# A gated feed-forward kernel: the gate by ScalarE's Silu in place of Tanh and a VectorE multiplication

**Profiler page.** How to read it: one execution, slowest core, us unless ns; L and a number is a source line. 1 busy time by engine, 2 the same in 40 slices (tenths; PEclk the granted TensorE clock), 3 DMA queues, 4 the chain that set the end, 5 groups by cost and what they waited for, 6 DMA issues and landing times.

```text
span 51.8 us, 1004 instructions; the slowest of 8 cores (50.8 to 51.8 us)
## 1 busy us (share of the span) xinstructions
PE 46.9 (90%) x242; PEld 28.7 (56%) x242; DVE 34.8 (67%) x76; ACT 22.5 (43%) x46; POOL 20.3 (39%) x50
## 2 busy tenths in 40 slices
PE   1997989799999999999999999999999999999700
PEld 1665798494575556152352454352377888888400
DVE  0000788699994799699899999994598997310420
ACT  0915884434529399284392527097440004002000
POOL 3798189930168924868000972009080000000000
PEclk9999999999999999999999999999999999999999
DMA  0196184799887200000000000000000000000042
GB/s 0 36 230 242 12 263 30 182 250 319 253 342 318 71 0 0 0 6 0 0 0 0 0 0 0 0 0 0 13 0 0 0 0 0 0 0 0 0 131 71
DMA packets 1753, 3.59 MB, mean 69 GB/s; under 512 B 202, under 2 KB 1098, under 8 KB 1620
## 3 DMA queue, kind: packets, MB, share of 16 engines
q1 hardware_dynamic: 1604, 3.46, 23.1%
q10 hardware_dynamic: 144, 0.07, 0.4%
HBM read 3.27 MB, written 0.26 MB: 68 GB/s over the span
## 4 chain that ended last, share of the span: by engine, by line
PE 77%; DMA 6%; ACT 5%; DVE 3%; issue 3%; DVEq 0%; ACTq 0%
PE psum L724 39%; PE psum L745 18%; DMA ctx<-ctx_in 6%; PE psum L683 3%; PE psum L694 3%; PE psum L739 2%; PE psum L790 2%; PE psum L767 2%; PE psum L690 2%; ACT ctxT L615 1%; ACT ctx_spare L612 1%; PE psum L732 1%; DVE probs L498 1%; ACT probs L628 1%; PE psum L810 1%
## 5 line engine op out<-in xcount | busy, mean ns | idle before, releaser
L724 PE MATMUL psum<-w,x2T 128*128 128x512 f32 (+2 forms) x48 | 21.5, 568 | 0.1
L724 PEld LDWEIGHTS psum<-w,x2T 128*128 128x128 f32 x48 | 8.0, 189 | 6.5 <-issue 5.7
L419 DVE SCALAR_TENSOR_TENSOR w<-words,psum 128x512 f32<-128x512 uint8 (+1 forms) x19 | 11.0, 622 | 0.8 <-PE psum L694 0.6
L745 PE MATMUL psum<-w_down,hiddenT 128*128 128x266 f32 (+1 forms) x40 | 9.5, 386 | 0.0
L745 PEld LDWEIGHTS psum<-w_down,hiddenT 128*128 128x128 f32 x40 | 7.3, 190 | 1.8 <-issue 0.7
L427 DVE SCALAR_TENSOR_TENSOR w_down<-down_words,psum 128x512 f32<-128x512 uint8 (+1 forms) x9 | 5.6, 684 | 1.4 <-PE psum L690 1.3
L580 ACT ACTIVATE pool_scales<-psum 128x512 f32<-128x512 f32 (+1 forms) x7 | 4.0, 573 | 5.4 <-PE psum L694 4.4
L276 POOL TENSOR_TENSOR w<-pool_words,pool_scales 128x512 f32<-128x512 bf16 (+1 forms) x5 | 5.5, 1102 | 2.0 <-ACT pool_scales L580 1.7
L363 DVE BATCH_NORM_STATS2 stats<-x 128x6 f32<-128x512 f32 x2 | 1.4, 694 | 6.3 <-DMA x<-x_in 5.3
L279 POOL TENSOR_TENSOR w_down<-pool_words,pool_scales 128x512 f32<-128x512 bf16 x2 | 2.3, 1170 | 5.2 <-ACT pool_scales L580 5.2
L675 PE MATMUL psum<-const-bfloat16-1.0 128*128 128x256 bf16 x14 | 3.1, 414 | 1.1 <-PEq L101 1.1
(11 more groups left out here) (120 smaller groups left out, 63.6 us busy)
## 6 DMA issues: line engine op xcount, KB each, us to landing
words<-words_in SPq DMA_DIRECT2D x2, 512.0 KB, 7.5
down_words<-down_in SPq DMA_DIRECT2D x1, 1024.0 KB, 10.6
words<-words_in SPq DMA_DIRECT2D x2, 176.0 KB, 2.6
ctx<-ctx_in SPq DMA_DIRECT2D x1, 256.0 KB, 3.3
x<-x_in SPq DMA_DIRECT2D x1, 256.0 KB, 3.7
table_words<-tables_in SPq DMA_DIRECT2D x1, 130.5 KB, 3.5
out<-y SPq DMA_DIRECT2D x1, 128.0 KB, 1.8
zq<-zeros_in SPq DMA_DIRECT2D x1, 88.0 KB, 5.0
```

The lines of the kernel that those rows point to most:

```text
L419: dve.scalar_tensor_tensor(out=w_gu[c][gu][:, t, 0:WIDTH[c]], in0=byte(words[c][:, gu, :], t), scalar=-CENTRE, in1=gather_bank(n)[:, 0:WID ...
L724: mm = pe.matmul(psum[:, acc_bank[c][gu], 0:width], x2T[:, t, :], w_gu[c][gu][:, t, 0:width], start=(t == 0), stop=(t == KT - 1), skip_gro ...
L745: return pe.matmul(down_ps[half][:, 0:width], hiddenT[:, i, :] if stationary is None else stationary, w_down[:, i, at:at + width], start=( ...
```

**Starting point.**

| what | value |
|---|---|
| time before, median of 2 runs | 53.17 us (53.16 to 53.18) |
| profiled execution, its own time | 53.33 us |
| its span, first to last instruction, slowest core (core 5) | 51.8 us (all cores 50.8 to 51.8) |
| granted TensorE clock, core 5 | 1.000 |
| TensorE matmuls busy | 46.9 us, 90% of the span |
| VectorE busy | 34.8 us, 67% |
| ScalarE busy | 22.5 us, 43% |
| GpSimd busy | 20.3 us, 39% |
| chain that ended last | TensorE 77%, DMA 6%, ScalarE 5%, VectorE 3%, issue 3% |

**Computes.**

```python
def ffn(x, ...):                       # x: rows after a layer norm, 512 wide; INTER = 1376
    Wg = dequant(gate_qweight, gate_scales, gate_qzeros, gate_g_idx)   # (w4 - (z4 + 1)) * scale
    Wu = dequant(up_qweight, up_scales, up_qzeros, up_g_idx)
    Wd = dequant(down_qweight, down_scales, down_qzeros, down_g_idx)
    h = silu(x @ Wg) * (x @ Wu)
    return h @ Wd

x = x + tanh(g_xattn[0]) * attention(ctx, ctx, layernorm(x))
x = x + tanh(g_ffn[0]) * ffn(layernorm(x), ...)
```

**Change tried.** ScalarE's gate becomes `silu(-rstd2 * g)` straight from PSUM, and writes the tile `gated`; VectorE's three `gate` instructions and the tile `tanh_g` are gone. GpSimd's factors change with it: `h_scale` is now `-rstd2 * tanh(g_ffn)`, and the separate halving of the tanh is gone. Silu isn't in the table loaded at the start, so a Silu of one column, placed behind the mean of x2, brings its table in before the real ones. The wait of the third gate for its buffer is now for `hidden_made`. The renaming of semaphores is left out below.

```diff
--- before.py
+++ after.py
@@ -163,14 +163,13 @@
         table_probe = sb("table_probe", [P, 1], F32)
         sums_wide = sb("sums_wide", [P, 2, 2, PACK, GI], F32)
         sum_left = sb("sum_left", [P, 3, P], F32)
-        tanh_g = sb("tanh_g", [P, 2, D], F32)
         gated = sb("gated", [P, 2, D], F32)
         hidden = sb("hidden", [P, DT, P], F32)
         hiddenT = sb("hiddenT", [P, DT, P], F32)
         last_hiddenT = sb("last_hiddenT", [P, P], F32)
         y = sb("y", [P, D], F32)
 
-        half_pow, veps1, score_scale, exp_bias, exp_sum, exp_inv, veps2, rstd2, tanh_scale, h_scale, tanh_half, ctx_mean, mean2 = (small[:, n:n + 1] for n in range(13))
+        half_pow, veps1, score_scale, exp_bias, exp_sum, exp_inv, veps2, rstd2, rstd2_neg, h_scale, ctx_mean, mean2 = (small[:, n:n + 1] for n in range(12))
 
         psum = stack.enter_context(nc.psum_tensor("psum", [P, 8, D], F32))
 
...
@@ -316,8 +315,6 @@
                 pool.tensor_copy(down_rows(n), four_times(high_half(source[:, GU_COLS:COLS]), GD)).then_inc(down_scales_placed, 1)
             left = scale_left[:, GU_COLS:COLS]
             pool.tensor_tensor(down_rows(2), four_times(left, GD), four_times(high_half(left), GD), ALU.subtract).then_inc(down_scales_placed, 1)
-            pool.wait_ge(tanhs_made, 1)
-            pool.tensor_scalar(tanh_half, tanhs[:, 1:2], 0.5, 0.0, ALU.mult, ALU.add).then_inc(tanh_halved, 1)
 
             pool.wait_ge(z_unpacked, 2)
             pool.tensor_scalar(z_float[:, :], z4[:, :], 1.0 - CENTRE, -1.0, ALU.add, ALU.mult).then_inc(zero_step, 1)
@@ -345,10 +342,9 @@
             pool.wait_ge(pool_ln2, 1)
             pool.tensor_tensor(rstd2, veps2, half_pow, ALU.pow).then_inc(pool_ln2, 1)
             pool.wait_ge(pool_ln2, 2)
-            pool.tensor_scalar(tanh_scale, rstd2, -0.5, 0.0, ALU.mult, ALU.add).then_inc(pool_ln2, 1)
-            pool.wait_ge(pool_ln2, 3)
-            pool.wait_ge(tanh_halved, 1)
-            pool.tensor_scalar(h_scale, rstd2, rstd2, tanh_half, ALU.mult, ALU.mult).then_inc(pool_ln2, 1)
+            pool.tensor_scalar(rstd2_neg, rstd2, -1.0, 0.0, ALU.mult, ALU.add).then_inc(pool_ln2, 1)
+            pool.wait_ge(tanhs_made, 1)
+            pool.tensor_scalar(h_scale, rstd2, tanhs[:, 1:2], -1.0, ALU.mult, ALU.mult).then_inc(pool_ln2, 1)
             form(2)
             pool.wait_ge(hot_down_made, 1)
             pool.tensor_copy(w_down[:, :, HOT:SECOND], hot_down[:, 0:DT, 0:GD]).then_inc(down_hot_made, 1)
@@ -432,12 +428,6 @@
                 dve.tensor_tensor(z_words[:, :], zq[:, 0, :], zq[:, 1, :], ALU.logical_shift_right).then_inc(z_unpacked, 1)
                 dve.wait_ge(z_unpacked, 1)
                 dve.tensor_scalar(z4[:, :], z_words[:, :], table_words[:, C_NIBBLE:C_NIBBLE + 1], None, ALU.bitwise_and).then_inc(z_unpacked, 1)
-
-            def gate(c):
-
-                dve.wait_ge(tanh_made, c + 1)
-                dve.scalar_tensor_tensor(out=gated[:, c % 2, 0:WIDTH[c]], in0=tanh_g[:, c % 2, 0:WIDTH[c]], scalar=1.0,
-                                         in1=psum[:, acc_bank[c][0], 0:WIDTH[c]], op0=ALU.add, op1=ALU.mult).then_inc(gated_made, 1)
 
             def form_hidden(c):
 
@@ -518,14 +508,12 @@
             unpack(words[1][:, 1, :], words_loaded[1])
             for n in (12, 13, 14):
                 weight(n)
-            gate(0)
             form_hidden(0)
             unpack(words[2][:, 0, :], words_loaded[2])
             for n in (16, 17, 18):
                 weight(n)
             down_one_hots()
             unpack(words[2][:, 1, :], words_loaded[2])
-            gate(1)
             for n in (20, 21, 22):
                 weight(n)
             form_hidden(1)
@@ -537,7 +525,6 @@
                 weight(n)
             for n in (28, 29, 30):
                 weight(n)
-            gate(2)
             form_hidden(2)
             for n in (32, 33, 34):
                 weight(n)
@@ -595,12 +582,12 @@
                 act.wait_ge(x2T_made, n + 1)
                 act.activation(x2T[:, n:n + tiles, :], x2T_bank[n].rearrange("p (t m) -> p t m", t=tiles), ACT.Copy).then_inc(x2T_copied, 1)
 
-            def gate_tanh(c):
+            def gate(c):
                 act.wait_ge(projected, 2 * c + 1)
-                act.wait_ge(pool_ln2, 4)
+                act.wait_ge(pool_ln2, 3)
                 if c >= 2:
-                    act.wait_ge(gated_made, c - 1)
-                act.activation(tanh_g[:, c % 2, 0:WIDTH[c]], psum[:, acc_bank[c][0], 0:WIDTH[c]], ACT.Tanh, scale=tanh_scale).then_inc(tanh_made, 1)
+                    act.wait_ge(hidden_made, c - 1)
+                act.activation(gated[:, c % 2, 0:WIDTH[c]], psum[:, acc_bank[c][0], 0:WIDTH[c]], ACT.Silu, scale=rstd2_neg).then_inc(gated_made, 1)
 
             def copy_hidden(c):
                 act.wait_ge(hidden_turned, c + 1)
@@ -631,6 +618,7 @@
             copy_x2T(1, 1)
             copy_x2T(2, 2)
             act.activation(mean2, mean2_ps, ACT.Identity, bias=moments[:, 0, 0:1]).then_inc(mean2_made, 1)
+            act.activation(table_probe[:, :], half_pow, ACT.Silu).then_inc(second_table, 1)
             copy_scales(0)
             centre_words(0)
             copy_two_tables(2, 1)
@@ -644,9 +632,9 @@
             act.activation(zero_table[:, :, :], zero_table_ps, ACT.Copy).then_inc(zeros_copied, 1)
             centre_words(2)
             copy_scales(2)
-            gate_tanh(0)
+            gate(0)
             copy_scales(3)
-            gate_tanh(1)
+            gate(1)
             centre_words(3)
             copy_hidden(0)
             copy_scales(4)
@@ -660,7 +648,7 @@
             copy_hidden(1)
             centre_words(6)
             copy_scales(6)
-            gate_tanh(2)
+            gate(2)
             copy_hidden(2)
             act.wait_ge(last_turned, 1)
             act.activation(last_hiddenT[:, :], last_turn_ps, ACT.Copy).then_inc(last_copied, 1)
```

More of the change, by code:

```diff
@@ L218, in build_program @@
         short_cols, long_cols = slice(LONG_COLS, GU_COLS), slice(0, LONG_COLS)
-        (first_table, x_loaded, ctx_loaded, tables_loaded, zeros_loaded, down_loaded, stored) = (sem(n) for n in (
-            "first_table", "x_loaded", "ctx_loaded", "tables_loaded", "zeros_loaded", "down_loaded", "stored"))
+        (first_table, second_table, x_loaded, ctx_loaded, tables_loaded, zeros_loaded, down_loaded, stored) = (sem(n) for n in (
+            "first_table", "second_table", "x_loaded", "ctx_loaded", "tables_loaded", "zeros_loaded", "down_loaded", "stored"))
         first_words_loaded = [sem("gate_words_loaded"), sem("up_words_loaded")]
@@ L239, in build_program @@
              "probs_made", "valued", "x2_made", "mean2_made", "x2T_made", "x2T_copied", "tanhs_made"))
[L240 to L243, removed]
+        (summed, sums_copied, sums_turned, sums_split, projected, gated_made, hidden_made, hidden_cleared, hidden_turned,
+         hiddenT_copied, down_summed, down_sums_copied, last_turned, last_copied, down_done, first_half_made, y_made) = (sem(n) for n in (
+             "summed", "sums_copied", "sums_turned", "sums_split", "projected", "gated_made", "hidden_made", "hidden_cleared",
+             "hidden_turned", "hiddenT_copied", "down_summed", "down_sums_copied", "last_turned", "last_copied", "down_done", "first_half_made", "y_made"))
         block = stack.enter_context(nc.Block())
```

**Effect.** Change in run time: +0.35%.

The change made the kernel a little slower: 53.33 us median (29 executions) against 53.17 us (28 executions). The ratio is 1.0035, with a 95% interval of 1.0018 to 1.0052, or 0.19 us with an interval of 0.10 to 0.28 us.

The account below looks back on a forecast made before the run. The prediction took TensorE to bound the kernel where the change acts: 53.17 us, less 0 for the gates, plus 0 to 0.1 for the load, gave 53.2 us, range 52.9 to 53.6, with 92% for within 2%.

Parts of the forecast that it names:

- TensorE bounds the kernel, so VectorE's relief is worth nothing: From 28 to 48.5 us TensorE is always busy; taking 1.9 us of gate multiplications from VectorE gains 0.
- Silu costs ScalarE what Tanh did: At ScalarE's gates, Silu was taken to cost about what Tanh did.
- The load takes 1.28 us and fits into ScalarE's idle time behind mean2: Behind mean2 ScalarE idles 1.29 us, until 13.55; a table load, 1.28 us the first time, fits there.
- 0 to 0.1 for the load: Term added for the second table load on ScalarE: 0 to 0.1 us; a later 1.00 us gap absorbs slight lateness.

**Why the prediction was right, and what it had not seen.**

The prediction was no change to within 2%, 53.2 us with 52.9 to 53.6. The kernel took 53.33 us, 1.0035 of the time before. The main cause of so small a change: TensorE, on which all the rest waits, keeps its work of 36.25 us from the first projection to the last down products, and one stall of ScalarE that the added instructions shifted adds 0.19 us to it.

- **TensorE bounds the kernel, so VectorE's relief is worth nothing: right.** TensorE is busy for the whole of the stretches from 28 to 48.5 us in both profiles. With the gate multiplications alone left out of the kernel before (no Silu, no second load) TensorE's stretch from the first projection to the last down products stayed at 36.25 us, and the time was 1.0010 of before (0.9986 to 1.0034). VectorE's 1.9 us turned into waiting: ahead of its gate and up weight tiles it waited 2.1 us in the profile after and 0.8 in the profile before, nearly all of it for TensorE's gathers.
- **Silu costs ScalarE what Tanh did: right.** The gates took 0.55 us for 352 columns and 0.68 us for 512; the Tanhs had taken 0.56 and 0.68 us. The Trainium skill, "ScalarE activation tables: per-element evaluation and per-set limits", section "What a function is on this engine", says that with the same operands an instruction costs the same whichever table it reads; the trace agrees.
- **The load takes 1.28 us and fits into ScalarE's idle time behind mean2: right.** It ran from 12.32 to 13.60 us among the weights' DMA transfers, and took 1.28 us on all 8 cores. ScalarE's next copy started 0.12 us behind its end, and ahead of the table copy at 15.28 us there were still 0.73 us of idle time. The Trainium skill, "ScalarE: Activation LUTs", section "What ACT_TABLE_LOAD costs", gives about 1283 ns for the load and about 1380 ns more for a drain at each switch. The first figure is what every load here took. The drain doesn't appear here: the one-column Silu started at 13.62 us, 0.02 us behind the load's end, and with the load moved behind the copy of zero_table the load itself started 0.02 us behind the end of that copy. The load is not free at every place, though: left to come on demand at the first gate, it kept VectorE waiting for 1.17 us, and TensorE's stretch grew to 36.36 us.
- **"0 to 0.1 for the load" as the only added cost: missed, as mechanism and a little as size.** The sum counted the added instructions by their own duration. They cost by their number. ScalarE's recorded instruction 60 starts 0.31 us later than it otherwise would after its wait (0.374 instead of 0.062 us), in the kernel before as well, on all 8 cores. Before, it is the centring of a weight tile, which nobody needs soon. The two added instructions make it the copy of zero_table. TensorE waits for that copy ahead of its fourth gathering. After, the gathering starts 0.42 us behind the moment when that wait passes (21.21 to 21.64 us); before, the wait passed at 21.02 us, so that the gathering could have started at 21.45 us, and it started at 21.57 us: 0.12 us of room. 0.31 less 0.12 is 0.19 us, and the step, from the start of two projections to that gathering, grew from 1.87 to 2.06 us. The forecast held all the same because this term is small beside its range of 0.7 us.

That is the main cause of the slowdown inside TensorE's chain, and three kernels show it. The kernel before with two one-column copies on ScalarE, and neither load nor Silu, has a like step (2.08 us) and took 1.0061 of the time before. With one such copy the step is 1.87 us and the ratio 1.0003. The kernel after with one ScalarE wait removed, its load and its Silu in place, is back at 1.87 us, and its whole TensorE stretch at the 36.25 us of before.

What stays open is a smaller part outside that stretch. The two kernels after in which the stretch was fully back at 36.25 us still took 1.0038 (1.0019 to 1.0056) and 1.0028 (1.0013 to 1.0042) of the time before; the kernel after itself, measured again, took 1.0061 (1.0035 to 1.0086) where the first comparison gave 1.0035. By these ratios 0.1 to 0.2 us lie ahead of TensorE's first projection or behind its last product. The first projection started at 11.07 us before and 11.26 us after (means of 8 cores), but single cores differ by 1 us there with the landing of their loads, and one profile of each kernel can't settle it. The kernel with two copies also lost some 0.1 us more than its step, without load or Silu, so no part of the change has been shown to be its cause. Nor is it in all measures: by the cores' spans, averaged over the 8 cores and all executions that enter the ratio, the kernel after, measured again, is 0.20 us longer than before, which is its stretch alone, and the two with the stretch restored are 0.11 and 0.14 us longer, each to within some 0.1 us.

How the stall comes about isn't shown either, but the trace ties it to the fetching of instructions. The profiles hold a few DMA packets of the kind that they call instruction, and the last one of 8 KB moved with the stall: on core 5 it started at 22.63 us before and at 20.83 us after, 0.69 and 0.68 us behind the start of ScalarE's recorded instruction 60. On all 8 cores it starts 0.64 to 0.96 us behind that instruction in the six profiles in which the stall delays it. In the other three (one copy added to the kernel before; in the kernel after, one wait removed or the load moved) the stall is hidden behind the copy of zero_table, and the packet starts 0.99 to 1.33 us behind the start of that copy. It starts after the stall, so it isn't what the stall waits for, and the trace doesn't name the engine for which it is fetched.

The Trainium skill, "Runtime: NRT & Kernel Launch", section "Instruction fetch mechanics", says that instructions come in blocks of 16 KiB and that crossing into the next block is mostly hidden. If the stall is such a crossing, which the packet of 8 KB suggests and doesn't prove, it cost nothing in the kernel before and 0.19 us in the kernel after. What is shown is that it keeps its place in the list, whatever instruction stands there and whenever it is reached (on core 5 at 19.8 us after and at 21.6 us before).

**What to carry to other kernels.**

An engine that is not the bottleneck can be relieved of 1.9 us for nothing. Look at what ended its idle time: where it is the bound engine, the relief becomes more waiting. Instructions added to an engine's list can cost by their number and not by their duration; when a step far behind the edit grows by a few tenths of a microsecond with the same value on every core, compare the engine's recorded waits and starts place by place, look for a packet of kind instruction that moves with them, and try the kernel before with as many one-column copies added. And for effects of some tenths of a per cent, a stretch of the bound engine that starts behind the loads (here 36.25 us, with at most 0.03 us between cores) says more than the time of the whole.

**What the runs showed of the hardware.**

- A stall of 0.31 us at one place of ScalarE's list, recorded instruction 60. It shows as 0.374 us from wait to start where an ordinary ACTIVATE stands there (0.39 to 0.40 us in the kernel before with two added copies and in the one without VectorE's gate multiplications). It is hidden where ScalarE is still busy with the copy of zero_table. Idle time ahead of the wait doesn't hide it: in the kernel before, ScalarE had been done for 0.6 us when the wait passed, and the 0.374 us came behind that.
- A DMA packet of kind instruction, of 8 KB, that follows the delayed instruction by 0.64 to 0.96 us on all 8 cores, wherever in time the stall falls (from 19.2 to 23.2 us).
- TensorE's sequencer passes the waits ahead of a gathering one after the other, 0.106 us apart: after, at 21.211, 21.316, 21.422 and 21.528 us, and the first weight load follows at 21.604 us. A late release by the first of four waits therefore reaches TensorE's matmuls about 0.4 us later.
- A second table load in mid-kernel took 1.28 us at each of three places, and the instruction behind it started within 0.02 us.
